# Graph layer: the edge loop's gather ring is allocated ahead of the projection stage, and its first four chunks are gathered at that stage's end

## The chip, the cores and the metric

The kernel runs on one core of one Trainium2 chip. The metric is the device time of one execution in microseconds (us), the median of several runs. The core has five instruction streams that meet only at semaphores: TensorE (PE), VectorE (DVE), ScalarE (ACT), GpSimd (POOL) and SyncE (SP, which here only starts transfers).

## What is computed

The input is a graph of 6250 nodes with 256 features and 200,000 edges sorted by destination. The part of the reference that the change touches:

```python
xw = (x @ W).reshape(N, H, C)                 # N=6250, H=8, C=32
a_src = einsum('nhc,hc->nh', xw, att_src);  a_dst = ...
e = leaky_relu(a_src[src] + a_dst[dst], 0.2)
alpha = softmax of e over the edges of each dst
out = segment_sum(xw[src] * alpha[:, :, None], dst)
```

Beside this graph attention runs a Taylor-style linear attention over all nodes (queries, keys and values from the same normalised rows; it needs sums over all nodes before any query can be answered). Behind both stand a layer norm, a router that sends each node to 2 of 16 experts, the experts, and a last norm.

## The kernel before

The kernel is a row of blocks. All engines leave a block together, at a barrier, and each block has its own list of instructions for each engine. Five blocks matter by name: setup (lines 210 to 512), projection (523 to 832), edge loop (836 to 1250), routing (1267 to 1593), experts and last norm (1597 on).

**Projection.** 50 tiles of 128 nodes. Per tile, PE multiplies by the weights; ACT copies a row of 264 words (xw and a_src) out of PSUM and SP writes it to the DRAM table `node_rows` (lines 600 and 811); POOL and DVE build products of the keys that PE sums (`features`, `products`). SP also rearranges the source indices into `src_lists` (line 817). At the end of the block:
- POOL, behind its last tile, does a `partition_all_reduce` of `gmax` (line 805), which needs DVE's `gmax` (line 758).
- PE turns the sums (688 to 691), DVE scales them to `mix_w` and `w_far` (761, 764), PE multiplies these by `meet` (694 to 697), and DVE subtracts the result (786).
- DVE makes `adm_parts` out of `adm` and `gmax_all` (775 to 784); it waits for the all-reduce.
- ACT writes zeros over `acc`, which the tiles had used as scratch (629 to 633).

**Edge loop.** 392 chunks of 512 edges are walked in 440 steps, since a chunk that spans two blocks of 128 destination nodes is used in two steps. The chunks' rows lie in a ring of R = 4 slots, `rows_g`.
- POOL issues the gathers: for each chunk four indirect transfers of 128 rows (lines 943 to 945), by indices that SP fetched into `idx` (two buffers of four chunks, line 961). The first four chunks wait only for `idx`. For each later chunk POOL first waits until DVE has made the last message out of the chunk that lies in the same slot (`msg_ready`, line 939).
- SP waits for the landing of each chunk and counts it on (`chunks_in`, 964 and 965); DVE waits for that count (1114).
- ACT loads the queries `qs` and two buffers of destination numbers `dst_all` (987, 991), and makes selection matrices from them (998, 1001): three ahead of its first step (1046, 1047), then one per step.
- A step s: PE spreads `adm_parts` over the edges by a selection matrix (1151), DVE adds the gathered a_src and takes the leaky relu (1112 to 1122), ACT takes the exponential (1034, 1036), DVE multiplies the gathered rows by it (`msg`, 1129), PE sums the messages by destination (1161), DVE adds the sum to `acc` (1068). The queries of the linear attention are cut into pieces that stand between these.

The gathers, as they stand before:

Of the kernel before, what the change touches and what calls it, by code (L numbers as in the profile page):

```python
# [12 lines left out]
I32 = mybir.dt.int32  # L13
# [6 lines left out]
P = 128  # L20
N = 6250
E = 200000
D = 256
# [106 lines left out]
def gps_layer(nc, x, src, dst, gnn_W, att_src, att_dst, gnn_bias, Wqkv, bqkv, Wproj, bproj, temperature,  # L130
# [12 lines left out]
    with top:  # L143
# [49 lines left out]
        need_row = tables[C:C + 1, :]  # L193
        first_row = tables[2 * C:2 * C + 1, 0:CHUNKS]
        acc_flat = acc[:].rearrange("p t f -> p (t f)")
        setup = ExitStack()
        adm = sb("adm", [P, T, 2 * H], ctx=setup)
        w_cat = sb("w_cat", [P, 2, 2 * D + 2 * D + 2 * H], ctx=setup)
# [8 lines left out]
        tg_sb = [sb(f"tg_sb{i}", [P, GK + P + 1], ctx=setup) for i in range(2)]  # L207

        with ExitStack() as c:
            raw = sb("raw", [P, 6, D], ctx=c)  # L210
            raw_w = sb("raw_w", [P, 2, D], ctx=c)
            raw_p = sb("raw_p", [P, 2, D], ctx=c)
            gw_t = sb("gw_t", [P, 2, D], ctx=c)
# [13 lines left out]
            ci = sb("ci", [1, CHUNKS], I32, ctx=c)  # L227
            cf = sb("cf", [1, CHUNKS], ctx=c)
            scol = sb("scol", [P, G4], ctx=c)
            cmp = sb("cmp", [P, G4, CHUNKS], ctx=c)  # L230
            ccol = sb("ccol", [P, G4], ctx=c)
            bcol = sb("bcol", [P, G4], ctx=c)
            b128 = sb("b128", [P, G4], ctx=c)
# [289 lines left out]
        with ExitStack() as c:  # L523
# [61 lines left out]
            @block.scalar  # L585
            def _(act):
                def normalise(t, s):
                    act.activation(xn[s][:], resid[:, bass.ds(t, 1), :].rearrange("p a f -> p (a f)"), ACT.Identity,
                                   bias=nmr[:, bass.ds(t, 1)], scale=rstd[:, bass.ds(t, 1)]).then_inc(xn_ready, 1)

                def take_xt(t, s):
                    act.wait_ge(xt_in_psum, t + 1)
                    wait(act, projected, t - 1)
                    act.copy(xt[s][:], p_t[:, 0:D].rearrange("p (a b) -> p a b", a=2)).then_inc(xt_ready, 1)

                def body(t, s):

                    act.wait_ge(projected, t + 1)
                    wait(act, row_out[s], (t - s) * 8)
                    act.copy(row[s][:], p_row[:, 0:ROW])  # L600
                    act.copy(a_s[:, bass.ds(t, 1), :], p_row[:, D:D + H].unsqueeze(1))
                    act.copy(adm[:, bass.ds(t, 1), 0:H], p_row[:, ROW:ROW + H].unsqueeze(1)).then_inc(row_ready, 1)
                    act.wait_ge(qkv_taken, t + 1)
                    act.activation(sq[:], qk[s][:], ACT.Square).then_inc(squared, 1)
                    if not (isinstance(t, int) and t == T - 1):
                        take_xt(t + 1, 1 - s)
                    if not (isinstance(t, int) and t >= T - 2):
                        normalise(t + 2, s)
                    act.wait_ge(squares_ready, t + 1)
                    act.sqrt(nrm[:], nrm[:]).then_inc(norms_ready, 1)  # L610
                    wait(act, summed, t - 1)
                    act.activation(vm[s][:], v[s][:], ACT.Copy, scale=mask[s][:])
                    act.wait_ge(k_ready, t + 1)
                    act.copy(p_k[:, 0:D].rearrange("p (h e) -> p h e", h=H), kk[s][:, :, 0:C]).then_inc(keys_out, 1)
                    act.activation(km[s][:].rearrange("p (h e) -> p h e", h=H), kk[s][:, :, 0:C], ACT.Copy,
                                   scale=mask[s][:]).then_inc(masked, 1)

                normalise(0, 0)
                normalise(1, 1)
                take_xt(0, 0)  # L620
                act.wait_ge(ones_set, 1)
                ring_peeled(act, T, 2, body)

                act.wait_ge(summed, T)
                for g in range(2):
                    act.copy(main_sb[g], p_main[g][:])
                    a = act.copy(tg_sb[g][:], p_tg[g][:, 0:GK + P + 1])
                a.then_inc(sums_ready, 1)
                for i in range(H):
                    act.copy(feat[1][:, i, :], zeros[:])  # L630
                act.wait_ge(main_turned, 1)
                for i in range(H):
                    act.copy(feat[0][:, i, :], zeros[:])

            @block.tensor
# [65 lines left out]
            def _(dve):  # L701
# [48 lines left out]
                    dve.drain()  # L750

                ring_peeled(dve, T, 2, body)
                dve.wait_ge(summed, T - 2)
                dve.wait_ge(keys_out, T)
                features(T - 1, 1, range(KV_UNITS)).then_inc(dve_feats, 1)

                dve.wait_ge(row_ready, T)
                dve.tensor_reduce(gmax[:], a_s[:].rearrange("p t h -> p h t"), AXX, ALU.max).then_inc(gmax_part, 1)
                dve.wait_ge(main_turned, 1)
                for g, bank in enumerate((p_row, p_qk)):  # L760
                    dve.tensor_scalar(mix_w[:, :, HALF * g:HALF * (g + 1), :], bank[:].rearrange("p (m j e) -> p m j e", m=FCH, j=HALF),
# [5 lines left out]
                for g in range(2):  # L767
# [3 lines left out]
                                             op0=ALU.mult, op1=ALU.mult)  # L771
                    dve.tensor_scalar(k_col[:, g:g + 1], tg_sb[g][:, GK + P:GK + P + 1], SCALE ** 2 * B_COEF, None, ALU.mult)
                    dve.tensor_scalar(v_col[:, g:g + 1], tg_sb[g][:, HT:HT + 1], SCALE ** 4 * C_COEF, None, ALU.mult)
                dve.wait_ge(gmax_ready, 1)
                dve.tensor_tensor(shift[:], adm[:, :, 0:H], gmax_all[:].unsqueeze(1).broadcast_to([P, T, H]), ALU.add)
                dve.drain()
                dve.scalar_tensor_tensor(out=adm[:, :, H:2 * H], in0=shift[:], scalar=SLOPE, in1=shift[:], op0=ALU.mult, op1=ALU.max)
                dve.drain()
                for part in range(3):
                    dve.tensor_copy(adm_parts[:, :, part, :], adm[:])  # L780
                    dve.drain()
                    if part < 2:
                        dve.tensor_tensor(adm[:], adm[:], adm_parts[:, :, part, :], ALU.subtract)
                        dve.drain()
                dve.wait_ge(met, 1)
                dve.tensor_scalar(mix_w[0:C, 0, :, :], p_t[0:C, 0:H * C].rearrange("p (h e) -> p h e", h=H), -0.25, None, ALU.mult)

# [1 line left out]
            def _(pool):  # L789
# [13 lines left out]
                pairs(pool, T, body)  # L803
                pool.wait_ge(gmax_part, 1)
                pool.partition_all_reduce(gmax_all[:], gmax[:], P, RMAX).then_inc(gmax_ready, 1)

            @block.sync
            def _(sp):
                def body(t, s):
                    sp.wait_ge(row_ready, t + 1)  # L810
                    sp.dma_start(node_rows[bass.ts(t, P), :], row[s][:]).then_inc(row_out[s], 16)
                    sp.wait_ge(q_ready, t + 1)
                    sp.dma_start(qn_dram[bass.ts(t, P), :], qst[s][:]).then_inc(q_out[s], 16)

                def with_lists(t, s):
                    body(t, s)
                    sp.dma_start(src_lists[:, bass.ts(t, LIST_CHUNKS), :],
                                 src[bass.ts(t, LIST_CHUNKS * CHUNK)].rearrange("(a p u) -> p a u", p=P, u=TILES_PER_CHUNK)).then_inc(lists_out, 16)

                pairs(sp, LIST_TILES, with_lists)  # L820
                for t in range(LIST_TILES, T):
                    body(t, t % 2)
                sp.wait_ge(lists_out, LIST_TILES * 16)
                for s in range(2):
                    sp.wait_ge(row_out[s], T // 2 * 16)
                    sp.wait_ge(q_out[s], T // 2 * 16)
# [5 lines left out]


        setup.close()
        TC = TILES_PER_CHUNK
        with ExitStack() as c:
            idx = [sb(f"idx{i}", [P, R, TC], I32, ctx=c) for i in range(2)]
            rows_g = sb("rows_g", [P, R, TC, ROW], ctx=c)
            msg = [sb(f"msg{i}", [P, TC, ROW], ctx=c) for i in range(2)]
            apart = [sb(f"apart{i}", [P, TC * P], BF16, ctx=c) for i in range(2)]  # L840
            dst_all = [sb(f"dst_all{i}", [P, R, TC * P], BF16, ctx=c) for i in range(2)]
# [20 lines left out]
            feat_used = sem("feat_used", c)  # L862
            y_summed = sem("y_summed", c)
            y_scaled = sem("y_scaled", c)
            idx_in = [sem(f"idx_in{i}", c) for i in range(2)]
            chunks_in = sem("chunks_in", c)
            gather_opened = sem("gather_opened", c)
            gathered = [sem(f"gathered{i}", c) for i in range(R)]
            sel_ready = sem("sel_ready", c)
            dst_in = [sem(f"dst_in{i}", c) for i in range(2)]  # L870
            sel_t_ready = sem("sel_t_ready", c)
# [60 lines left out]
            def _(pool):  # L932
# [2 lines left out]
                    return pool.value_load(first_row[0:1, bass.ds(ch - (R - 1), 1)], min_val=1, max_val=STEPS)  # L935

                def body(ch, q, j, done):
                    if done is not None:
                        pool.wait_ge(msg_ready, done)
                    if j == 0:  # L940
                        pool.wait_ge(idx_in[q], (ch - q * R) * (16 // R // 2) + 16)
                    pool.sem_inc(gather_opened, 1)
                    for u in range(TC):
                        pool.indirect_dma_start(rows_g[:, j, u, :], None, node_rows,  # L944
                                                bass.IndirectOffsetOnAxis(ap=idx[q][:, j, u:u + 1], axis=0)).then_inc(gathered[j], 16)

                for j in range(R):
                    body(j, 0, j, None)
                done = [last_use(R + j) for j in range(R)]
                for j in range(R):  # L950
                    body(R + j, 1, j, done[j])
# [5 lines left out]

            @block.sync
            def _(sp):
                def fetch(ch, q):  # L960
                    sp.dma_start(idx[q][:], src_lists[:, bass.ds(ch, R), :]).then_inc(idx_in[q], 16)

                def arrived(ch, j):
                    sp.wait_ge(gathered[j], chunk_in(ch, j))
                    sp.sem_inc(chunks_in, 1)  # L965
# [1 line left out]
                def body(ch, q, more):  # L967
                    for j in range(R):
                        arrived(ch + j, j)
                    if more:  # L970
                        fetch(ch + 2 * R, q)

                fetch(0, 0)
                fetch(R, 1)
                body(0, 0, True)
                body(R, 1, True)
                for i in range(1, CHUNKS // (2 * R) - 1):
# [903 lines left out]
```

## Time and profile before

| what | value |
|---|---|
| median of 3 runs (lowest, highest) | 3244.35 us (3242.36, 3245.18) |
| the profiled execution: span | 3251.7 us |
| busy in it: PE, DVE, POOL, ACT | 2607.0, 2245.8, 2005.7, 1343.0 us |
| edge loop: first to last gather issued | 470.5 to 2439.5 us |
| gathers in it (line 944) | 1568, mean 951 ns |
| HBM traffic | 139 GB/s over the span |

The span is that of one profiled execution and is the base of every sum below; the page gives no other time of it. The median of unprofiled runs is 7.35 us below it. "Idle before" is the time in which an engine did nothing ahead of an instruction, with what ended it; "issue" means that nothing in the profile released it. On POOL, an indirect transfer counts as busy while POOL issues it, not while the data moves.

### The profile page before, as it was taken

Reading aid. Unit: us, or ns where it says so; the run is one execution under the profiler, and the core shown is the slowest. Engines: PE = TensorE matmul, PEld = TensorE weight load, DVE = VectorE, ACT = ScalarE, POOL = GpSimd, SP = SyncE. Lnnn points to the kernel's source line nnn. Section 1 sums busy time; section 2 is a strip of 40 time slices with the busy share of each in tenths; the row PEclk is TensorE's granted clock in tenths of the full one; section 3 lists DMA queues with packets and bytes.
Section 4 is the critical chain, followed back from the end, with each engine's and each line's share of the span. In section 5 each row is a group of like instructions: output and inputs, shape, how many; then the busy total and the mean of one; then the engine's idle time right before and its main releaser. Section 6 shows DMA issues by size and latency. Waiting matters only on the chain. (4 is left out here: it accounts for less than half of the span.)

```text
span 3251.7 us, 53650 instructions
## 1 busy us (share of the span) xinstructions
PE 2607.0 (80%) x12447; PEld 1725.7 (53%) x12447; DVE 2245.8 (69%) x5185; ACT 1343.0 (41%) x3219; POOL 2005.7 (62%) x2128
## 2 busy tenths in 40 slices
PE   4999968797878879887888978788763509999987
PEld 2555534444545454554545445454442508888875
DVE  7888867787878777777777878787769804222228
ACT  1444445454545545454455545455431102222223
POOL 1666657777777777777777777777773752222220
PEclk9999988899989898899989989999985559999999
DMA  5111125545454544544445554544440247777756
GB/s 152 38 36 37 38 63 145 141 141 147 136 148 136 148 142 140 141 141 141 142 141 148 142 142 142 141 141 142 141 140 13 100 147 232 233 234 233 232 181 203
DMA packets 305265, 453.73 MB, mean 140 GB/s; under 512 B 117079, under 2 KB 206148, under 8 KB 305017
## 3 DMA queue, kind: packets, MB, share of 16 engines
q0 software_dynamic: 87024, 243.45, 26.5%
q1 hardware_dynamic: 187469, 135.23, 14.5%
q10 hardware_dynamic: 30540, 72.47, 6.7%
q8 instruction: 83, 1.36, 0.2%
q14 instruction: 149, 1.22, 0.1%
HBM read 395.75 MB, written 56.83 MB: 139 GB/s over the span
## 5 line engine op out<-in xcount | busy, mean ns | idle before, releaser
L944 POOL DMA_INDIRECT rows_g<-node_rows,idx x1568 | 1490.6, 951 | 493.1 <-issue 450.2
L1161 PE MATMUL p_m<-msg,sel 128*128 128x264 f32 x3520 | 1020.5, 439 | 275.1 <-DVE msg L1129 192.3
L1161 PEld LDWEIGHTS p_m<-msg,sel 128*128 128x128 f32 x3520 | 712.3, 213 | 410.2 <-issue 288.4
L1129 DVE TENSOR_TENSOR msg<-rows_g,p_w 128x1024 f32<-128x1024 f32 x440 | 535.0, 1216 | 15.7 <-ACT p_w L1034 12.8
L1034 ACT ACTIVATE p_w<-lg 128x32 f32<-128x32 f32 x440 | 88.5, 201 | 799.7 <-DVE lg L1122 799.3
L1741 POOL DMA_INDIRECT moe<-ysb,token x128 | 123.5, 965 | 377.2 <-DVE ysb L1729 355.8
L1001 ACT ACTIVATE sel_t<-apart,ones 128x512 bf16<-128x512 bf16 x443 | 319.8, 722 | 32.1 <-issue 2.1
L1059 DVE TENSOR_TENSOR sel<-p_w,dst_t 128x512 f32<-128x512 f32 x441 | 304.1, 690 | 25.4 <-issue 7.5
L998 ACT ACTIVATE apart<-dst_all,iota_neg 128x512 bf16<-128x512 bf16 x443 | 313.3, 707 | 8.9 <-DMA dst_all<-dst_bc 8.9
L1118 DVE TENSOR_TENSOR lg<-rows_g,ends 128x32 f32<-128x32 f32 x440 | 85.5, 194 | 327.1 <-SPq L965 220.2
L1697 ACT ACTIVATE ht<-e_ph,ba 128x256 f32<-128x256 f32 x256 | 100.5, 475 | 451.2 <-PE e_ph L1667 451.2
L1014 ACT ACTIVATE qfeat<-p_scr 128x512 f32<-128x512 f32 x442 | 240.7, 590 | 102.6 <-PE p_scr L1178 88.8
L1151 PEld LDWEIGHTS p_sp<-adm_parts,sel_t 128*128 128x128 bf16 x1768 | 90.1, 98 | 352.0 <-issue 344.1
L1178 PE MATMUL p_scr<-q_t,sel_sum 32*128 32x512 f32 x832 | 262.0, 673 | 5.6 <-DVE q_gram L1079 5.4
L1667 PE MATMUL e_ph<-xst,wa 128*128 128x256 f32 x1024 | 233.6, 381 | 5.4 <-DMA bb<-in_L_ffn_b_dram 4.5
L1676 PE MATMUL e_py<-wb,ht 128*128 128x256 f32 x1024 | 231.4, 379 | 0.0
L1706 DVE COPY xst<-e_px 128x512 f32<-128x512 f32 x64 | 44.3, 692 | 269.1 <-PE e_px L1657 269.1
L1667 PEld LDWEIGHTS e_ph<-xst,wa 128*128 128x128 f32 x1024 | 195.6, 191 | 33.3 <-DMA bb<-in_L_ffn_b_dram 3.6
L1676 PEld LDWEIGHTS e_py<-wb,ht 128*128 128x128 f32 x1024 | 189.7, 190 | 23.2
L1151 PE MATMUL p_sp<-adm_parts,sel_t 128*128 x1768 | 120.6, 187 | 94.1 <-DVE lg L1122 79.9
L1068 DVE TENSOR_TENSOR acc<-acc,p_m 128x264 f32 x440 | 188.8, 429 | 4.6 <-issue 2.7
L520 POOL TENSOR_TENSOR acc<-kk 128x512 f32<-128x512 f32 x150 | 167.8, 1148 | 0.0
(317 smaller groups left out, 3416.7 us busy)
## 6 DMA issues: line engine op xcount, KB each, us to landing
dst_all<-dst_bc ACTq DMA_DIRECT2D x112, 512.0 KB
wa<-in_L_ffn_w_dram SPq DMA_DIRECT2D x64, 512.0 KB, 3.6
wb<-in_L_ffn_w_dram SPq DMA_DIRECT2D x64, 512.0 KB, 4.8
rows_g<-node_rows,idx POOLq DMA_INDIRECT x1568
xs<-slot_x SPq DMA_DIRECT2D x64, 258.0 KB, 3.9
ya<-moe SPq DMA_DIRECT2D x48, 256.0 KB, 3.5
bb<-in_L_ffn_b_dram SPq DMA_DIRECT2D x64, 128.0 KB, 5.3
qs<-qn_dram ACTq DMA_DIRECT2D x14, 512.0 KB
```

What stands on the lines that cost most here:

```text
L944: pool.indirect_dma_start(rows_g[:, j, u, :], None, node_rows, bass.IndirectOffsetOnAxis(ap=idx[q][:, j, u:u + 1], axis=0)).then_inc(gathe ...
L998: act.activation(apart[j % 2][:], dst_all[q][:, j, :], ACT.Square, bias=iota_neg[:])
L1001: act.activation(sel_t[j][:], apart[j % 2][:], ACT.Relu, bias=ones[:, 0:1], scale=-1.0).then_inc(sel_t_ready, 1)
L1014: act.activation(feat[slot(name)][:], bank(name)[:], ACT.Square).then_inc(act_freed, 1)
L1059: dve.tensor_tensor(sel[j][:], p_w[:, P:2 * P].unsqueeze(1).broadcast_to([P, TC, P]), d.unsqueeze(2).broadcast_to([P, TC, P]), ALU.is_equa ...
L1068: dve.tensor_tensor(a, a, p_m[j % 2][:, 0:ROW], ALU.add).then_inc(acc_added, 1)
L1129: dve.tensor_tensor(m4, g3[:, :, 0:D].rearrange("p u (h e) -> p u h e", h=H), p_w[:, 0:TC * H].rearrange("p (u h) -> p u h", u=TC).unsquee ...
L1151: mm = pe.matmul(p_e(j)[:, u * 6 * H:(u + 1) * 6 * H], sel_t[j][:, u * P:(u + 1) * P], adm_parts[:, bass.ds(b, 1), :, :].rearrange("p a r ...
L1161: mm = pe.matmul(p_m[j % 2][:, 0:ROW], sel[j][:, u, :], msg[j % 2][:, u, :], start=(u == 0), stop=(u == TC - 1))
L1178: pe.matmul(bank(name)[:], sel_sum[rows, m * P:(m + 1) * P], q_t[g][rows, :], start=True, stop=True).then_inc(act_filled, 1)
L1667: mm = pe.matmul(p_h[s % 2][:, m * SLOT_ROWS:(m + 1) * SLOT_ROWS], wa[s][:, k, m * P:(m + 1) * P], xst[s % 2][:, k, :], start=(k == 0), st ...
L1676: mm = pe.matmul(p_y[s % 2][:, a * D:(a + 1) * D], ht[s % 2][:, k, a * P:(a + 1) * P], wb[s][:, k, :], start=(k == 0), stop=(k == KF - 1))
```

## The change

Nothing is computed differently. `idx`, `rows_g` and their semaphores are now allocated before setup, so that they exist in the projection block; two scratch tiles of setup, `raw` and `cmp`, become views into `rows_g`. The first four chunks' gathers move from the head of the edge loop to the end of POOL's list in the projection block, behind the all-reduce; SP's first two index fetches move to the end of its list there. DVE's `gmax` moves ahead of the last tile's features, `adm_parts` ahead of the scaling of `mix_w`, and half of the second group of zeros moves from ACT to DVE.

```diff
+        idx = [sb(f"idx{i}", [P, R, TC], I32, ctx=early) for i in range(2)]
+        rows_g = sb("rows_g", [P, R, TC, ROW], ctx=early)
...
+        def gather(pool, q, j):
+            pool.sem_inc(gather_opened, 1)
+            for u in range(TC):
+                pool.indirect_dma_start(rows_g[:, j, u, :], None, node_rows,
+                                        bass.IndirectOffsetOnAxis(ap=idx[q][:, j, u:u + 1], axis=0)).then_inc(gathered[j], 16)
+
+        def fetch_lists(sp, ch, q):
+            sp.dma_start(idx[q][:], src_lists[:, bass.ds(ch, R), :]).then_inc(idx_in[q], 16)
...
-            raw = sb("raw", [P, 6, D], ctx=c)
+            spare = rows_g[:].rearrange("p r u f -> p (r u f)")
+            at_raw = 4 * CHUNKS
+            raw = spare[:, at_raw:at_raw + 6 * D].rearrange("p (m f) -> p m f", m=6)
-            cmp = sb("cmp", [P, G4, CHUNKS], ctx=c)
+            cmp = spare[:, 0:4 * CHUNKS].rearrange("p (g s) -> p g s", g=G4)
...  # projection, scalar
                 act.wait_ge(main_turned, 1)
-                for i in range(H):
+                for i in range(H // 2):
                     act.copy(feat[0][:, i, :], zeros[:])
...  # projection, vector
                 ring_peeled(dve, T, 2, body)
+                dve.wait_ge(row_ready, T)
+                dve.tensor_reduce(gmax[:], a_s[:].rearrange("p t h -> p h t"), AXX, ALU.max).then_inc(gmax_part, 1)
                 dve.wait_ge(summed, T - 2)
                 dve.wait_ge(keys_out, T)
                 features(T - 1, 1, range(KV_UNITS)).then_inc(dve_feats, 1)
 
-                dve.wait_ge(row_ready, T)
-                dve.tensor_reduce(gmax[:], a_s[:].rearrange("p t h -> p h t"), AXX, ALU.max).then_inc(gmax_part, 1)
+                dve.wait_ge(gmax_ready, 1)
+                (shift, adm and adm_parts: the lines 775 to 784, moved here)
                 dve.wait_ge(main_turned, 1)
                 (mix_w, w_far, w_lin, w_gram, k_col, v_col as before)
-                dve.wait_ge(gmax_ready, 1)
-                (shift, adm and adm_parts)
+                for i in range(H // 2, H):
+                    dve.memset(feat[0][:, i, :], 0.0)
                 dve.wait_ge(met, 1)
...  # projection, gpsimd
                 pool.partition_all_reduce(gmax_all[:], gmax[:], P, RMAX).then_inc(gmax_ready, 1)
+                for s in range(2):
+                    pool.wait_ge(row_out[s], T // 2 * 16)
+                pool.wait_ge(idx_in[0], 16)
+                for j in range(R):
+                    gather(pool, 0, j)
...  # projection, sync
                 sp.wait_ge(lists_out, LIST_TILES * 16)
+                fetch_lists(sp, 0, 0)
+                fetch_lists(sp, R, 1)
...  # edge loop, gpsimd
-                for j in range(R):
-                    body(j, 0, j, None)
                 done = [last_use(R + j) for j in range(R)]
                 for j in range(R):
                     body(R + j, 1, j, done[j])
...  # edge loop, sync
-                fetch(0, 0)
-                fetch(R, 1)
                 body(0, 0, True)
```

## Rows read from the trace of the kernel before

**Rows 1.** Busy us (xinstructions) of PE, PEld, DVE, ACT, POOL, seventeenth gather to last.

```profile
490.80:2440.40 1949.60, 1592.94 (x7460) 961.92 (x7460) 1501.95 (x3183) 989.28 (x2239) 1475.12 (x1552) 0.91 0.50 142
```

**Rows 2.** POOL's waits, 467 to 2620 us; the last numbers: total us, times, longest.

```profile
POOL rows_g L944 <- DVE msg L1129: 29.2, 92, 1.4
POOL rows_g L944 <- DMA idx<-src_lists: 13.8, 1, 13.8
```

**Rows 3.** Line 944 alone, its duration in ns (min/median/max).

```profile
L944 POOL DMA_INDIRECT rows_g<-node_rows,idx x1568: 944/949/1458, 470.5 to 2439.5; - x196
```

**Rows 4.** Timeline, end of the projection block: start, us, engine, line [idle before].

```profile
446.04 3.08 DVE L520 TENSOR_TENSOR acc<-p_k,kk 128x512 f32<-128x512 f32 x5 [0.51 <-ACT p_k L614]
...
449.04 0.87 DVE L758 TENSOR_REDUCE gmax<-a_s 128x8 f32<-128x400 f32 x1
...
450.16 0.40 POOL L801 COPY ktail<-kk 128x256 f32<-128x256 f32 x1
...
456.31 0.40 POOL L805 PARTITION_ALL_REDUCE gmax_all<-gmax  x1 [5.75 <-issue]
...
458.48 0.69 DVE L761 TENSOR_SCALAR mix_w<-p_row 128x512 f32<-128x512 f32 x1 [8.57 <-PE p_k L690]
...
459.68 0.48 DVE L764 SCALAR_TENSOR_TENSOR w_far<-p_k,head_ones 128x128 f32<-128x128 f32 x2
...
460.22 3.48 PE L694 MATMUL p_tv<-mix_w,meet 128*32 128x256 f32 x8 [1.78 <-DVE w_far L764]
...
461.12 0.56 DVE L775 TENSOR_TENSOR shift<-adm,gmax_all 128x400 f32<-128x400 f32 x1
...
463.53 0.60 PE L697 MATMUL p_tv<-w_far,meet 128*32 128x128 f32 x4
...
465.85 0.58 DVE L780 CAST adm_parts<-adm 128x800 bf16<-128x800 f32 x1
466.50 0.41 DVE L786 TENSOR_SCALAR mix_w<-p_tv 32x256 f32<-32x256 f32 x1
467.18 0.82 SPq L961 DMA_DIRECT2D idx<-src_lists  x2
```

**Rows 5.** SP's own waits, 440 to 500 us.

```profile
SPq L826 <- DMA qn_dram<-qst: 2.2, 1, 2.2
```

**Rows 6.** Timeline, the edge loop's first steps.

```profile
470.49 1.19 POOL L944 DMA_INDIRECT rows_g<-node_rows,idx  x1 [13.78 <-DMA idx<-src_lists]
...
473.25 0.72 ACT L998 ACTIVATE apart<-dst_all,iota_neg 128x512 bf16<-128x512 bf16 x1 [8.94 <-DMA dst_all<-dst_bc]
...
477.59 1.28 ACT L1034 ACT_TABLE_LOAD   x1
...
479.22 1.22 DVE L1129 TENSOR_TENSOR msg<-rows_g,p_w 128x1024 f32<-128x1024 f32 x1 [0.86 <-ACT p_w L1034]
...
489.53 0.95 POOL L944 DMA_INDIRECT rows_g<-node_rows,idx  x1 [0.30 <-issue]
...
490.78 0.95 POOL L944 DMA_INDIRECT rows_g<-node_rows,idx  x1 [0.30 <-issue]
...
491.39 1.22 DVE L1129 TENSOR_TENSOR msg<-rows_g,p_w 128x1024 f32<-128x1024 f32 x1
...
495.14 1.22 DVE L1129 TENSOR_TENSOR msg<-rows_g,p_w 128x1024 f32<-128x1024 f32 x1
```

**Rows 7.** Timeline of POOL alone, in setup and at the head of routing.

```profile
1.50 0.24 POOL L345 IOTA iota_i<- 128x128 int32 x1 [0.29 <-issue]
...
2449.89 0.29 POOL L1571 TENSOR_SCALAR_AFFINE_SELECT tri<-ones 128x128 f32<-128x128 f32 x1 [9.49 <-POOLq L836]
2457.73 0.13 POOL L1573 IOTA zpad_i<- 128x2 int32 x1 [7.54 <-issue]
```

**Rows 8.** Timeline in routing: an indirect transfer issued beside DVE's work.

```profile
2539.81 2.89 DVE L1362 SCALAR_TENSOR_TENSOR resid<-acc,resid 128x1280 f32<-128x1280 f32 x2
2539.94 2.19 POOL L1590 DMA_INDIRECT slot_x<-acc,places  x1 [0.30 <-issue]
```

More of the change, by code:

```diff
@@ L195, in gps_layer @@
         acc_flat = acc[:].rearrange("p t f -> p (t f)")
+        TC = TILES_PER_CHUNK
+        idx = [sb(f"idx{i}", [P, R, TC], I32, ctx=early) for i in range(2)]
+        rows_g = sb("rows_g", [P, R, TC, ROW], ctx=early)
+        idx_in = [sem(f"idx_in{i}", early) for i in range(2)]
+        gather_opened = sem("gather_opened", early)
+        gathered = [sem(f"gathered{i}", early) for i in range(R)]
+        def gather(pool, q, j):
[5 more added lines that the diff above has]
+            sp.dma_start(idx[q][:], src_lists[:, bass.ds(ch, R), :]).then_inc(idx_in[q], 16)
         setup = ExitStack()
@@ L755, in _ @@
                 features(T - 1, 1, range(KV_UNITS)).then_inc(dve_feats, 1)
-                dve.wait_ge(row_ready, T)
-                dve.tensor_reduce(gmax[:], a_s[:].rearrange("p t h -> p h t"), AXX, ALU.max).then_inc(gmax_part, 1)
+                dve.wait_ge(gmax_ready, 1)
+                dve.tensor_tensor(shift[:], adm[:, :, 0:H], gmax_all[:].unsqueeze(1).broadcast_to([P, T, H]), ALU.add)
+                dve.drain()
+                dve.scalar_tensor_tensor(out=adm[:, :, H:2 * H], in0=shift[:], scalar=SLOPE, in1=shift[:], op0=ALU.mult, op1=ALU.max)
+                dve.drain()
+                for part in range(3):
+                    dve.tensor_copy(adm_parts[:, :, part, :], adm[:])
+                    dve.drain()
+                    if part < 2:
+                        dve.tensor_tensor(adm[:], adm[:], adm_parts[:, :, part, :], ALU.subtract)
+                        dve.drain()
                 dve.wait_ge(main_turned, 1)
@@ L773, in _ @@
                     dve.tensor_scalar(v_col[:, g:g + 1], tg_sb[g][:, HT:HT + 1], SCALE ** 4 * C_COEF, None, ALU.mult)
-                dve.wait_ge(gmax_ready, 1)
[L775 to L784, printed above, removed]
+                for i in range(H // 2, H):
+                    dve.memset(feat[0][:, i, :], 0.0)
                 dve.wait_ge(met, 1)
@@ L834, in gps_layer @@
         setup.close()
-        TC = TILES_PER_CHUNK
         with ExitStack() as c:
-            idx = [sb(f"idx{i}", [P, R, TC], I32, ctx=c) for i in range(2)]
-            rows_g = sb("rows_g", [P, R, TC, ROW], ctx=c)
             msg = [sb(f"msg{i}", [P, TC, ROW], ctx=c) for i in range(2)]
@@ L864, in gps_layer @@
             y_scaled = sem("y_scaled", c)
-            idx_in = [sem(f"idx_in{i}", c) for i in range(2)]
             chunks_in = sem("chunks_in", c)
-            gather_opened = sem("gather_opened", c)
-            gathered = [sem(f"gathered{i}", c) for i in range(R)]
             sel_ready = sem("sel_ready", c)
@@ L937, in body @@
                 def body(ch, q, j, done):
-                    if done is not None:
-                        pool.wait_ge(msg_ready, done)
+                    pool.wait_ge(msg_ready, done)
                     if j == 0:
                         pool.wait_ge(idx_in[q], (ch - q * R) * (16 // R // 2) + 16)
[L942 to L945, printed above, removed]
-                for j in range(R):
-                    body(j, 0, j, None)
+                    gather(pool, q, j)
                 done = [last_use(R + j) for j in range(R)]
@@ L959, in _ @@
             def _(sp):
-                def fetch(ch, q):
-                    sp.dma_start(idx[q][:], src_lists[:, bass.ds(ch, R), :]).then_inc(idx_in[q], 16)
                 def arrived(ch, j):
@@ L970, in body @@
                     if more:
-                        fetch(ch + 2 * R, q)
-                fetch(0, 0)
-                fetch(R, 1)
+                        fetch_lists(sp, ch + 2 * R, q)
                 body(0, 0, True)
```

## The prediction, made before the change was run

> **What bounds the kernel now.** I began with busy time by stretch [rows 1]: from the seventeenth gather to the last, PE is busy 82% and POOL 76% of 1949.6 us. By these shares PE looks like the limit. The reader should instead divide by the count: POOL issues 1552 gathers there, 1949.6 / 1552 = 1.256 us each, and a single gather takes 0.949 us by its median, with 0.30 us of "issue" before it, 1.25 us together [rows 3, 6]. So POOL goes from gather to gather nearly without a break; its 76% is a full engine. The waits agree: in the whole loop POOL was released by a message only 92 times, for 29.2 us in all, of which 92 x 0.30 = 27.6 is the usual gap, and never longer than 1.4 us [rows 2]. The edge loop is one chain of gathers. Its end is the time at which that chain becomes continuous plus 1.256 us for each gather left, and everything behind it moves with that end.
>
> What counts for the change is therefore one moment: when the seventeenth gather (the first of chunk 4) starts, since the sixteen before it are what moves. Before, it starts at 490.78, straight behind the sixteenth, which ends at 489.53 + 0.95 = 490.48 [rows 6]. The first sixteen had begun at 470.49, when their indices had landed, after 13.8 us without work for POOL [rows 2, 6].
>
> **The gathers, moved.** Their waits first. SP's last wait in the projection block is for the query rows, 2.2 us [rows 5], behind everything else that it had written, so the node table and the lists are long in DRAM before POOL is done. The two index fetches now leave SP at about 447 instead of 467.18; they landed in 470.49 - 467.18 = 3.3 us [rows 4, 6], so by 451. POOL's own list is later: its last tile ends at 450.56 and the all-reduce at 456.31 + 0.40 = 456.71 [rows 4]. Moving `gmax` earlier doesn't help here: it was there at 449.91, before POOL came to it. So gather 1 starts at 456.71 + 0.30 = 457.01. The sixteen take 490.48 - 470.49 = 19.99 us [rows 6], and POOL is done at 477.00, some 13.5 us earlier than before.
>
> **The barrier, moved with them.** POOL's issue time is work in the projection block, and no engine leaves the block before POOL. Before, the block ended with DVE's last instruction at 466.50 + 0.41 = 466.91, and SP's first of the next block came 0.27 us later, at 467.18 [rows 4]. Now the block ends at 477.00 and the loop begins at 477.27, 10.09 us later.
>
> **What the loop does then.** The seventeenth gather must wait for the message of step 0 (chunk 0 lies in its slot). Before, that message began at 479.22 and ended at 480.44, 13.26 us behind the loop's beginning, and it was not the gathers that set this: the last to come was ACT's exponential [rows 6]. ACT gets its first destination numbers at 473.25, 6.07 us into the loop, makes three selections, loads its table (477.59, 1.28 us) and only then takes the exponential [rows 6]. None of this moves ahead of the barrier. So the message ends at 477.27 + 13.26 = 490.53, POOL starts at 490.53 + 0.30 = 490.83, and the seventeenth gather moves from 490.78 to 490.83: by +0.05 us. The 13.5 us that POOL gains it loses waiting for a message that the barrier made 10.1 us later.
>
> Behind that the chain holds. Chunk 5 needs POOL's four issues, 5.02 us later, and message 1; the loop makes a message in 495.14 - 491.39 = 3.75 us where its rows are there [rows 6], and now the first four chunks' rows are. So messages 1 to 3 come before POOL asks.
>
> **The rest of the diff** lies under POOL's cover. DVE's `gmax` (0.87 us) ahead of the last features uses 0.51 us in which DVE was idle; the features end some 0.4 us later, at 449.5, still ahead of POOL's last product at 450.56, for which PE waits too [rows 4]. `adm_parts` ahead of `mix_w` begins at 456.8 and takes 465.85 + 0.58 - 461.12 = 5.31 us; then `mix_w` and `w_far` take 460.16 - 458.48 = 1.68, PE's product 464.13 - 460.22 = 3.91, and line 786 0.41 [rows 4]: 456.8 + 11.3, with the small gaps 468.2. That is 1.3 us later than before, since PE no longer multiplies beside `adm_parts`; it is hidden by POOL (477.0) and would cost 1.3 if POOL's cover were gone. The zeros moved to DVE fall in its wait for PE. The setup views move no instruction.
>
> **Costs that no row shows.** (a) The gathers now run beside `adm_parts`. Below: nothing, since 1568 gathers beside a busy DVE have a median of 0.949 us and the longest 1.458 [rows 1, 3]. Above: the whole 5.31 us. Nearest row: an issue that took 2.19 us beside two DVE operations on two SBUF inputs, 1.24 us over 0.95 [rows 8]. I take that once, +1.2. (b) The all-reduce's true end: nobody waited for it before, so it lies between 456.71 and 461.12, where DVE passed its wait [rows 4]: 0 to +4.4; I take 0, by its own row. (c) The barrier behind POOL's issue: 0 to about 1 us more; I take 0. (d) The load of the destination numbers, now without index fetches beside it but with the last gathers: the 6.07 us may change by 1 either way; I take 0.
>
> The "DVE blocks DMA" box of the Trainium skill, SBUF — State Buffer (section SBUF: two separate sides), says that GpSimd cannot write descriptors while VectorE runs an operation in a two-port mode, such as a copy inside SBUF. Rows 8 show such a lengthening, though for another kind of operation; by the rule the three casts of `adm_parts` would block the gathers for 3 x 0.58 = 1.7 us, and the sum would be 1.8 instead of 1.3.
>
> **Sum.** 0.05 + 1.2 = +1.3 us on the span of 3251.7. That span is 7.35 us above the median of the runs, 0.2%, too little to scale 1.3: 3244.35 + 1.3 = 3245.6 us.
>
> **Rivals.**
> - *POOL's code, loaded again* (slower). POOL stood still for 5.75 us before the all-reduce, and for 7.54 us before an IOTA in routing, with no releaser; an IOTA in setup had 0.29 [rows 4, 7]. If indirect transfers needed the same kind of change behind the all-reduce, gather 1, the barrier and the seventeenth gather come 5.75 to 7.54 us later, 3250 to 3252 in all, about 3251. It decides if that stop is over 6.5 us. Before, it would have been hidden in the 13.8 us of waiting. Against it: the IOTA's stop in routing says that nothing was changed back in the meantime. The Trainium skill, GPSIMD Engine Reference (section Instruction dispatch), says that the first call to a freshly loaded kernel costs about 6 us with no visible instruction. By that rule the two stops are loads, and a third of 6 us would make an estimated 3250.4. Chance 0.06.
> - *The barrier doesn't wait for the issuing* (faster): POOL's queue runs on to the barrier while the gathers are still being written. Then DVE ends the block at 468.2, the loop begins at 468.5, message 0 ends at 481.7 and the seventeenth gather starts at 482.0: 8.8 us less, 3235.6. Against it: the 0.30 us before each gather looks like one waiting for the one before. Chance 0.05.
> - *All 13.5 us are kept* (faster): 3230.9. POOL would have to go on at 477.3, past the wait for message 0, which the code doesn't allow. Chance 0.02.
> - *The first messages don't keep ahead* (slower): behind the longer wait at the barrier the first steps run slower than the 3.75 us above, and chunk 5 or 6 waits for its message. Its price is at most a few of the 1.4 us stalls [rows 2], +2 to +4, about 3248. Chance 0.05.
>
> **How the numbers follow.** The forecast holds 0.80, the rivals 0.18, and 0.02 stays for what I don't see. 0.2% is 6.5 us, about what a measurement of this kernel can tell from no change: below 3237.9 is faster, above 3250.8 slower. Faster: 0.05 + 0.02 = 0.07. Slower: half of the first rival, 0.03, and 0.04 for the upper bounds of (a) and (b) together with it or with what I don't see. The same: 0.86. The bounds give the forecast -1 to +5, 3243 to 3249; with the spread of the runs, 1 to 2 us, and the edge of the first rival I say 3241 to 3250.
>
> **What would show it.** Right: sixteen gathers from about 457 to 477, the barrier behind them; the first `dst_all` selection near 483; message 0 near 489.3 to 490.5; the seventeenth gather within 2 us of 490.8 after some 13 us of POOL idle that DVE's message ends; from there 1.256 us a gather. Wrong: a gap of 6 us behind the all-reduce, a loop that begins near 468, or a seventeenth gather before 488 or behind 496.

## The result and the profile after

The changed kernel takes 3249.88 us (median of 21 runs, 3247.71 to 3254.11), the kernel before in the same runs 3245.14 (3241.78 to 3250.52). The ratio is 1.0016, with a 95% interval from 1.0010 to 1.0022: slower by 3.2 to 7.1 us, and the medians differ by 4.7 us. The forecast was 3245.6, +1.3 us, and in effect no change. The direction of the small term was right, its size was not, and the interval doesn't contain 1.

The two profiled executions hardly differ in span (3251.7 before, 3251.0 after), though the timed runs do. The span before lies above even the slowest of its 21 timed runs, and its gathers were a little slower: a median of 949 ns [rows 3] against 946 after, and 1948.7 us from the seventeenth to the last against 1945.9. So the spans of one execution each can't show this change; the places at which things begin can.

The timeline of the changed kernel, the projection block's end and the loop's first steps (start, us, engine, line; it answers to [rows 4, 6]; ACTq is ACT's queue, whose load of `qs` marks the loop's beginning):

```profile
455.79 0.39 POOL L826 PARTITION_ALL_REDUCE gmax_all<-gmax  x1 [5.78 <-issue]
...
456.38 1.47 POOL L207 DMA_INDIRECT rows_g<-node_rows,idx  x1 [0.20 <-issue]
...
457.52 0.71 DVE L784 CAST adm_parts<-adm 128x800 bf16<-128x800 f32 x1
...
459.37 0.64 DVE L784 CAST adm_parts<-adm 128x800 bf16<-128x800 f32 x1
459.40 0.94 POOL L207 DMA_INDIRECT rows_g<-node_rows,idx  x1 [0.30 <-issue]
...
460.65 1.25 POOL L207 DMA_INDIRECT rows_g<-node_rows,idx  x1 [0.30 <-issue]
...
467.27 0.41 DVE L807 TENSOR_SCALAR mix_w<-p_tv 32x256 f32<-32x256 f32 x1 [0.58 <-PE p_tv L716]
...
475.94 0.95 POOL L207 DMA_INDIRECT rows_g<-node_rows,idx  x1 [0.30 <-issue]
479.67 0.44 ACTq L998 DMA_DIRECT2D qs<-qn_dram  x1
...
485.70 0.72 ACT L1009 ACTIVATE apart<-dst_all,iota_neg 128x512 bf16<-128x512 bf16 x1 [24.02 <-DMA dst_all<-dst_bc]
...
490.04 1.28 ACT L1045 ACT_TABLE_LOAD   x1
...
491.67 1.22 DVE L1140 TENSOR_TENSOR msg<-rows_g,p_w 128x1024 f32<-128x1024 f32 x1 [2.50 <-ACT p_w L1045]
...
493.74 0.94 POOL L207 DMA_INDIRECT rows_g<-node_rows,idx  x1 [16.85 <-DVE msg L1140]
...
495.19 1.22 DVE L1140 TENSOR_TENSOR msg<-rows_g,p_w 128x1024 f32<-128x1024 f32 x1 [0.36 <-ACT p_w L1045]
```

Read it from the end of the all-reduce, since the block as a whole lies some 0.5 us earlier in this execution. Before, the seventeenth gather starts 490.78 - 456.71 = 34.07 us behind the all-reduce [rows 4, 6]; now 493.74 - 456.18 = 37.56, +3.49 us. The sixteen gathers are there from 456.38 to 476.89, DVE is done at 467.68, and yet the loop begins only at 479.67, 2.78 us behind POOL's last issue. POOL then stands still for 16.85 us until message 0, whose rows have long been there: DVE now waits 2.50 us for ACT's exponential alone.

Where POOL waits in the stretch from 467 to 2620 us (total us, times, longest; it answers to [rows 2]):

```profile
POOL rows_g L207 <- DVE msg L1140: 51.2, 104, 16.8
```

One wait of 16.8 is new. The rest, 34.4 us in 103 times, is the usual 0.3 us each, as before: behind the seventeenth gather the chain is unbroken in both kernels.

### The profile page after: what moved, and what is told of

It reads as the page before. It is cut to its first block and busy times, and to the rows that moved or that the text cites. A ratio compares the mean times of both kernels' runs of the same rounds, so it can differ in the third digit from the quotient of the medians.

```text
span 3251.0 us, 53651 instructions
## 1 busy us (share of the span) xinstructions
PE 2602.4 (80%) x12447; PEld 1725.2 (53%) x12447; DVE 2252.6 (69%) x5189; ACT 1340.3 (41%) x3215; POOL 2000.5 (62%) x2128
```

## Experiments

All are timed as a ratio to the kernel before, on the same chip in the same minutes. "Seventeenth" is the start of the seventeenth gather, counted from the end of the all-reduce, and its shift against the 34.07 of before is the prediction that the theory makes for the time.

| kernel | seventeenth | shift, us | ratio by the shift | measured ratio, 95% interval |
|---|---|---|---|---|
| changed | 37.56 | +3.49 | 1.0011 | 1.0016 [1.0010, 1.0022] |
| e1, no chunk early | 32.97 | -1.10 | 0.9997 | 1.0001 [0.9992, 1.0010] |
| e2, one chunk early | 27.72 | -6.35 | 0.9980 | 0.9983 [0.9970, 0.9995] |
| e3, two chunks early | 27.42 | -6.65 | 0.9980 | 0.9982 [0.9973, 0.9991] |
| e4, old DVE order | 37.37 | +3.30 | 1.0010 | 1.0009 [1.0000, 1.0018] |
| e7, destinations early | 32.02 | -2.05 | 0.9994 | 0.9996 [0.9987, 1.0005] |
| e8, two chunks, destinations early, old DVE order | 24.21 | -9.86 | 0.9970 | 0.9969 [0.9957, 0.9981] |
| e9, ring early, nothing else | 34.57 | +0.50 | 1.0002 | 0.9997 [0.9988, 1.0006] |

All eight measured intervals hold the ratio that the shift gives; they reach 2 to 4 us to either side. The shift is not the whole time: from the seventeenth gather to the last, these eight executions and that of before took 1942.7 to 1948.7 us, so one execution can stray by as much as the shifts.

e5, e6, e10 and e11 were run once each, for their traces: 8.7, 1.7, 13.6 and 5.6 us above before, where their shifts are 6.5, 4.7, 9.0 and 4.3. Single times show no more than the direction.

**e1: no gather ahead of the barrier.**

```diff
-                (row_out and idx_in waits, four chunks' gathers, projection, gpsimd)
...  # edge loop, gpsimd
+                pool.wait_ge(idx_in[0], 16)
+                for j in range(R):
+                    gather(pool, 0, j)
```

> The first sixteen gathers go back to the head of the edge loop; the early ring, the early index fetches, DVE's new order and the split zeros stay. Theory (the barrier waits for POOL's issuing, and message 0 counts from the barrier): the projection block ends with DVE at about 467.7, the loop begins at 468.0, the sixteen are issued from 468.3 to 488.3 without a wait for indices, and the seventeenth starts at 488.6: 5.2 us earlier than in the changed kernel (493.74) and 2.2 earlier than before (490.78), so about 3243 us. Rival (the slowdown comes from DVE's order or from the new addresses of the ring): it stays 3 to 5 us above the kernel before.

The timeline of e1, the block's end and the loop's head:

```profile
467.52 0.41 DVE L807 TENSOR_SCALAR mix_w<-p_tv 32x256 f32<-32x256 f32 x1 [0.93 <-PE p_tv L716]
468.21 0.44 ACTq L996 DMA_DIRECT2D qs<-qn_dram  x1
...
469.02 1.19 POOL L207 DMA_INDIRECT rows_g<-node_rows,idx  x1 [12.74 <-POOLq L542]
```

With DVE last, the loop begins 0.28 us behind it, as before. The seventeenth gather starts at 489.25, not at the expected 488.6: POOL took 0.8 us from the loop's beginning to its first gather, where I had given it 0.3. The slowdown of the changed kernel is gone, so neither DVE's order nor the addresses make it. The gain of 2.2 us that I expected is not there: 1.1 by the trace, and nothing that the timing can tell from zero.

**e2 and e3: one and two chunks early.** The loop bounds alone change:

```diff
-                for j in range(R):          # projection, gpsimd
+                for j in range(1):          # e3: range(2)
                     gather(pool, 0, j)
...  # edge loop, gpsimd
+                for j in range(1, R):       # e3: range(2, R)
+                    gather(pool, 0, j)
```

> Only chunk 0 is gathered in the projection block, chunks 1 to 3 at the head of the edge loop. Theory: POOL ends its four at about 462, ahead of DVE (467.7), so the loop begins at 468.0; the other twelve take 468.3 to 483.3, message 0 ends at 481.2; the seventeenth gather starts at 483.5, 7.3 us earlier than before: about 3238 us, ratio 0.9978. Rival (DVE's order or addresses): 3 to 5 us slower than before, as the changed kernel. A third way, that each gather ahead of the barrier costs as much as it saves: no change against the kernel before.

> Chunks 0 and 1 are gathered in the projection block, 2 and 3 in the loop. Theory: POOL ends its eight at about 466.9, near DVE's end at 467.7. If the 2.8 us between POOL's last issue and the loop's beginning, seen in the changed kernel, belong to gathers as such, the loop begins at 469.7 and the seventeenth gather, held by message 0, starts at 483.7 (7 us less than before, 3238 us); if they don't, the loop begins at 468.0 and it starts at 482.1 (8.7 less, 3236 us). Rival (DVE's order or addresses): 3 to 5 us slower than before.

The timeline of e2:

```profile
460.61 1.24 POOL L207 DMA_INDIRECT rows_g<-node_rows,idx  x1 [0.30 <-issue]
...
467.43 0.41 DVE L807 TENSOR_SCALAR mix_w<-p_tv 32x256 f32<-32x256 f32 x1 [0.79 <-PE p_tv L716]
468.11 0.44 ACTq L1000 DMA_DIRECT2D qs<-qn_dram  x1
```

and of e3:

```profile
466.20 0.94 POOL L207 DMA_INDIRECT rows_g<-node_rows,idx  x1 [0.30 <-issue]
...
467.84 0.41 DVE L807 TENSOR_SCALAR mix_w<-p_tv 32x256 f32<-32x256 f32 x1 [0.90 <-PE p_tv L716]
469.55 0.44 ACTq L1000 DMA_DIRECT2D qs<-qn_dram  x1
...
481.77 1.22 DVE L1142 TENSOR_TENSOR msg<-rows_g,p_w 128x1024 f32<-128x1024 f32 x1 [2.50 <-ACT p_w L1047]
...
483.84 0.94 POOL L207 DMA_INDIRECT rows_g<-node_rows,idx  x1 [3.85 <-DVE msg L1142]
```

Both gain about what the theory says, 0.17% and 0.18%, by the trace 6.4 and 6.7 us of the expected 7.3 and 7. In e2 POOL is done 6 us ahead of DVE, the barrier costs 0.27 us as before, and the four gathers hold nothing up. In e3 POOL's last issue ends at 467.14, ahead of DVE's end at 468.25, and still the loop begins 1.30 us behind DVE and 2.41 behind POOL: something of POOL's lasts longer than its last issue. And the seventeenth gather again waits for message 0.

**e4: DVE's and ACT's old order**, with all the zeros back on ACT and all sixteen gathers early.

```diff
                 ring_peeled(dve, T, 2, body)
-                (gmax)
                 (features of the last tile)
+                (gmax)
-                (adm_parts)
                 (mix_w, w_far, w_lin, ...)
+                (adm_parts)
```

> DVE's order and ACT's zeros as in the kernel before; all sixteen gathers stay ahead of the barrier. Theory: DVE's end of the block is 8 to 10 us inside POOL's cover, so nothing moves: the loop begins 2.8 us behind POOL's last issue, near 479.7, the seventeenth gather at 493.7, 3 to 5 us slower than before. Rival (DVE's order is the cause): back to the time of the kernel before. If the beside-running adm_parts lengthened the first gathers (20.5 instead of 20.0 us), up to 0.5 us is gained or nothing.

```profile
464.15 0.41 DVE L805 TENSOR_SCALAR mix_w<-p_tv 32x256 f32<-32x256 f32 x1
...
474.54 0.95 POOL L207 DMA_INDIRECT rows_g<-node_rows,idx  x1 [0.30 <-issue]
478.29 0.44 ACTq L996 DMA_DIRECT2D qs<-qn_dram  x1
```

DVE ends 10.9 us ahead of POOL, and the loop begins 2.80 us behind POOL's last issue, as in the changed kernel. These edits were under cover, as predicted.

**e5, e6, e11 and e10: what are the 2.8 us?** In e5 POOL does a memset behind the gathers; in e6 it waits for their landing and then does a shorter one; in e11 a drain and then that memset. e10 has no gather ahead of the barrier (the sixteen stand at the head of the loop, as in e1) and five memsets with a drain behind each. `drain` asks POOL to finish what it has begun before it goes on.

```diff
                 for j in range(R):
                     gather(pool, 0, j)
+                pool.memset(pad_t[:], 0.0)                    # e5: 128 x 4800 bf16
...
+                for j in range(R):                            # e6
+                    pool.wait_ge(gathered[j], 16 * TC)
+                pool.memset(pad_t[:], 0.0)                    #     128 x 512 f32
...
+                pool.drain()                                  # e11
+                pool.memset(pad_t[:], 0.0)                    #     128 x 512 f32
...
-                (the early gathers)                           # e10
+                for i in range(5):
+                    pool.memset(pad_t[:], 0.0)                #     128 x 4800 bf16
+                    pool.drain()
```

> The changed kernel with one POOL memset of 9600 bytes per partition behind the sixteen gathers, of some 2 to 4 us, so that POOL's last work in the block is no transfer. If the 2.8 us between POOL's last issue and the loop's beginning belong to the gathers (they must be finished before POOL leaves the block), the loop begins within 0.5 us of the memset's end, or still 2.8 us behind the last gather's issue if the memset is shorter. If any last instruction of POOL costs this at the barrier, the loop begins 2.8 us behind the memset's end.

> The changed kernel, where POOL waits at the end of the block until all sixteen gathers have landed and then does a short memset. Theory (the barrier waits for the landing): the memset starts 2 to 2.5 us behind the last issue's end and the loop begins where it did, 2.8 us behind that end, give or take 0.5. Rival (the 2.8 us are something else, and run one after the other with the landing): the loop begins 4.5 us or more behind the last issue's end.

The timeline of e5, and then of e6:

```profile
476.01 0.94 POOL L207 DMA_INDIRECT rows_g<-node_rows,idx  x1 [0.30 <-issue]
476.95 4.12 POOL L833 MEMSET pad_t<- 128x4800 bf16 x1
482.69 0.44 ACTq L1000 DMA_DIRECT2D qs<-qn_dram  x1
```

```profile
475.36 0.95 POOL L207 DMA_INDIRECT rows_g<-node_rows,idx  x1 [0.30 <-issue]
478.27 0.53 POOL L835 MEMSET pad_t<- 128x512 f32 x1 [1.96 <-DMA rows_g<-node_rows,idx]
480.41 0.44 ACTq L1002 DMA_DIRECT2D qs<-qn_dram  x1
```

Neither answer of e5 came out: the loop begins 1.62 us behind the memset's end, neither within 0.5 nor 2.8. e6 missed both of its answers too, with 4.10 us from the last issue's end to the loop. It rules out the plain waiting for the data: they are there 1.96 us behind the last issue, and yet the loop begins 1.61 us behind the memset that follows. So I first took the 1.6 us for the price of a POOL that comes last, whatever it did. e10 tests that, and e11 looks for the place.

> No gather ahead of the barrier; in their place POOL does five memsets of 4.1 us each with a drain behind each, so that it is as late at the barrier as in the changed kernel (about 477) without having issued a transfer. If an engine POOL that comes last costs 1.6 us at the barrier, as behind the single memset, the loop begins at about 478.4; if the 1.6 us came from the gathers ahead of that memset, it begins at 477.1, 0.3 behind the last memset. The gathers then start in the loop: the seventeenth near 499, the time some 7 us above before.

> The changed kernel with a drain of POOL behind the sixteen gathers and a short memset (0.5 us) behind the drain. Theory now (POOL's own queue needs 1.3 to 2.5 us behind indirect transfers before it can leave a block, whether or not they have landed): the memset starts 1.3 to 2.5 us behind the last issue's end and the loop begins 0.3 to 0.4 us behind the memset's end. Rival (a drain is done at once, and the time is spent in the leaving itself): the memset starts within 0.3 us and the loop begins 1.6 us behind the memset's end.

The timeline of e10 with the durations of its memsets in ns (min/median/max), and then of e11:

```profile
L829 POOL MEMSET pad_t<- x5: 4098/4329/4349, 456.2 to 473.9; 128x4800 bf16 x5
...
456.17 21.80 POOL L829 MEMSET pad_t<- 128x4800 bf16 x5
...
457.65 3.15 DVE L785 CAST adm_parts<-adm 128x800 bf16<-128x800 f32 x1
...
478.34 0.44 ACTq L1000 DMA_DIRECT2D qs<-qn_dram  x1
```

```profile
476.06 0.94 POOL L207 DMA_INDIRECT rows_g<-node_rows,idx  x1 [0.30 <-issue]
479.57 0.52 POOL L834 MEMSET pad_t<- 128x512 f32 x1 [2.57 <-issue]
480.40 0.44 ACTq L1001 DMA_DIRECT2D qs<-qn_dram  x1
```

e10: without gathers, the loop begins 0.37 us behind POOL's last memset (456.17 + 21.80 = 477.97), so a late POOL as such costs nothing at the barrier. e11: a drain of POOL behind sixteen gathers lasts 2.57 us, and with that done the loop begins 0.31 us behind the memset. In e10, 0.11 to 0.14 us lie between one memset and the next, with a drain in between. So the 2.78 us are POOL coming to rest behind its indirect transfers, which leaving a block asks of it, plus the usual 0.3 of the barrier. Why some 1.3 us of it are left when the data have landed (e6), or when a memset of 4.12 us has run since the last issue (e5), stays open.

**e7: the destination numbers loaded ahead of the barrier**, all sixteen gathers early.

```diff
...  # projection, scalar (dst_all and dst_in allocated with the ring)
                 ring_peeled(act, T, 2, body)
+                for q in range(2):
+                    load_dst(act, q * R, q)
                 act.wait_ge(summed, T)
...  # edge loop, scalar
-                for q in range(2):
-                    load_dst(q * R, q)
```

> The changed kernel with the first two loads of destination numbers issued by ACT ahead of the barrier, where it waits for PE; all sixteen gathers stay ahead of the barrier. Theory (message 0, and with it the seventeenth gather, counts from the barrier through ACT's load, three selections and the table load): ACT's first selection starts with the loop at 479.7 instead of 485.7, message 0 ends at 486.9, the seventeenth gather starts at 487.7, 6.0 us earlier than in the changed kernel (493.7) and 3 earlier than before: about 3243 us. Rival (what gates message 0 is not the load): the seventeenth gather stays at 493.7 and the time 3 to 5 us above before.

```profile
479.69 0.43 ACTq L1005 DMA_DIRECT2D qs<-qn_dram  x1
...
480.17 0.72 ACT L1011 ACTIVATE apart<-dst_all,iota_neg 128x512 bf16<-128x512 bf16 x1 [18.04 <-PEq L549]
...
486.14 1.22 DVE L1140 TENSOR_TENSOR msg<-rows_g,p_w 128x1024 f32<-128x1024 f32 x1 [2.50 <-ACT p_w L1047]
...
488.21 0.94 POOL L207 DMA_INDIRECT rows_g<-node_rows,idx  x1 [11.30 <-DVE msg L1140]
```

The loop begins where it did, but ACT starts at once; message 0 and the seventeenth gather come 5.5 us earlier (493.74 to 488.21). The gate is the one that was named: barrier, load, three selections, table, exponential. In the timed runs this takes the slowdown away; the gain of 2 us against before is too small for their interval.

**e8: two chunks early, destinations early, DVE's old order.** The edits of e3, e4 and e7 together.

> Two chunks ahead of the barrier instead of four, DVE's old order, and the destination numbers loaded ahead of the barrier. Theory: POOL's eight issues end at about 466.9, the loop begins 2.4 us later at 469.3, the other eight run from 470.0 to 480.0, message 0 ends at 476.5, so the seventeenth gather follows without a wait at 480.0: 10.8 us earlier than before, about 3234 to 3236 us, ratio 0.997. Rival (the loop's end is not tied to the seventeenth gather): a gain of less than 3 us.

```profile
466.24 0.94 POOL L207 DMA_INDIRECT rows_g<-node_rows,idx  x1 [0.30 <-issue]
469.60 0.43 ACTq L1005 DMA_DIRECT2D qs<-qn_dram  x1
...
476.05 1.22 DVE L1140 TENSOR_TENSOR msg<-rows_g,p_w 128x1024 f32<-128x1024 f32 x1 [2.46 <-ACT p_w L1047]
...
480.33 0.95 POOL L207 DMA_INDIRECT rows_g<-node_rows,idx  x1 [0.30 <-issue]
```

3235.58 us, 0.9969 [0.9957, 0.9981] of before: the fastest version. Message 0 ends at 477.27, ahead of POOL's sixteenth gather, so the chain has only one break, 3.15 us at the barrier. Two gathers ahead of it took 1.39 and 1.42 us.

**e9: the early ring alone.** The kernel before with the allocation and the two views of the change, fetches and gathers where they were.

> The kernel before with the ring, its indices and semaphores allocated ahead of setup and with raw and cmp as views in the ring, and nothing else: index fetches and gathers at the head of the loop, DVE's old order. Theory (the change acts only through the barrier): the seventeenth gather starts 34 us behind the all-reduce's end, as before, and the time is that of before within 0.1%. Rival (the new addresses cost something on their own, which would be the 1 to 2 us that the timed runs show beyond the shift of the seventeenth gather): 1 to 2 us slower, ratio 1.0005.

0.9997 [0.9988, 1.0006]: no cost of the new addresses is seen. The interval still holds the rival's 1.0005, so up to 2 us of it are not ruled out. The 1 to 2 us by which the timed runs of the changed kernel lie above its shift are inside the interval of that kernel, and where they come from stays open.

## Why the forecast missed

Counted from the all-reduce's end, term by term, the way to the seventeenth gather:

| term | forecast, us | after, us | difference |
|---|---|---|---|
| to the first gather | 0.30 | 0.20 | -0.10 |
| sixteen gathers (with the +1.2 of cost (a)) | 21.19 | 20.51 | -0.68 |
| POOL's last issue to the loop's beginning | 0.27 | 2.78 | +2.51 |
| loop's beginning to the end of message 0 | 13.26 | 13.22 | -0.04 |
| message 0 to the seventeenth gather | 0.30 | 0.85 | +0.55 |
| sum | 35.32 | 37.56 | +2.24 |

- **The mechanism was right.** POOL's issue holds the barrier, message 0 counts from the barrier and holds the seventeenth gather, and the 13.5 us that POOL gains are lost there. e2, e3 and e7 each loosen one link, e8 two, and each gets back about what the link costs.
- **The step that failed is cost (c)**, "The barrier behind POOL's issue: 0 to about 1 us more; I take 0." It was 2.5 us more, outside its bounds. I had taken the 0.27 us of a barrier that DVE reaches last [rows 4] for one that POOL reaches last with gathers behind it, and gave no reason for the 0. e11 shows the missing time as a drain of 2.57 us. I had put this under costs that no row shows, but the trace of before has such a barrier, at the end of the experts' block, which POOL leaves last behind its transfers to `moe`:

```profile
3155.57 0.96 POOL L1741 DMA_INDIRECT moe<-ysb,token  x1 [0.30 <-issue]
3159.83 0.39 SPq L1853 DMA_DIRECT2D ya<-moe  x1
```

The last issue ends at 3156.53, and the next block, that of the last norm, begins 3.30 us later. POOL's list waits there for its transfers to land as well, so the row holds more than the drain. In place of the 0.27 it would have made +4.3 us out of the forecast's +1.3.

- **A smaller one:** I took the 0.30 us between two gathers for the way from a released wait to a gather. It is 0.85 us, alike in the changed kernel, e3, e4 and e7.
- **Cost (a) was too dear.** The first and the fourth gather took 1.47 and 1.25 us beside DVE's casts; a loop that opens with them has 1.19 and 0.95 [rows 6]. That is 0.6 us instead of 1.2. The rule of the Trainium skill, SBUF — State Buffer (section SBUF: two separate sides), that GpSimd cannot write descriptors while VectorE runs an operation in a two-port mode, asked for an estimated 1.7 us. This trace agrees in part: two gathers of four were lengthened, by a third of that in all, while the third ran beside the second cast and kept its 0.94 us.
- **The rivals fell.** The first gather starts 0.20 us behind the all-reduce, so nothing stops POOL in between. The barrier does wait for the issuing. Messages 0, 1 and 2 begin 3.5 and 3.7 us apart (491.67, 495.19, 498.88), and the chain behind the seventeenth gather isn't broken.
- **DVE's end** was put at 468.2 on the clock of before and came at 467.68 in an execution that runs 0.5 us earlier: its cover was real (e4).
- **The range** of 3241 to 3250 holds the measured 3249.88 at its edge, and in part by luck: the term (c) lies 1.5 us beyond its bound, while the errors of the sixteen gathers (-0.68) and of the released wait (+0.55) nearly cancel.

## What to carry to other kernels

Work that is moved ahead of a barrier has to end ahead of the last engine there, with what the engine needs to come to rest; what goes beyond that is paid by every engine. Here four gathers fitted; with eight the loop began 1.30 us behind DVE's end instead of 0.27, with sixteen 11.99. Before a transfer is moved ahead, ask what the first consumer waits for last: here a load on another queue. Moving that one too gave 5.5 us with sixteen gathers early (e7) and 3.2 more with eight (e8 against e3, with DVE's old order as well). Take the price of a barrier from a row in which the same engine is last, doing the same kind of work.

## What the runs showed of the hardware

- A drain of POOL lasted 2.57 us behind sixteen indirect transfers (e11); behind a memset it lies within the 0.11 to 0.14 us between two memsets (e10). Where POOL left a block last, the next began 2.4 us (eight gathers: e3, e8) to 2.8 us (sixteen) behind its last issue, and 1.6 us behind a memset that followed the gathers (e5, e6).
- POOL's memset and DVE's casts exclude each other: beside the memsets of e10 (4.10 to 4.35 us) the three casts of `adm_parts` took 3.15 to 3.33 us each, where before they took 0.58 [rows 4]; the two subtractions between them kept their 0.99 us. The Trainium skill, SBUF — State Buffer (section SBUF: two separate sides), calls the port pair that the two engines share an exclusive lock. This trace agrees for the casts: each ended 0.43 to 0.44 us behind the end of the memset beside it.
- Indirect transfers ran 0.20 us behind the all-reduce, while the IOTA in routing still had its stop: 7.54 us before [rows 7], 7.36 after.
